# A graph-attention and expert layer on one core: the last group in pairs, the first in halves, five groups' means from x1, and the first picks on GpSimd

## The chip, the cores and the metric

The kernel runs on one core of one Trainium2 chip. The metric is device time in microseconds (us) of a whole execution. A core has TensorE (PE, matmuls and transposes), VectorE (DVE), ScalarE (ACT), GpSimd (POOL) and SyncE (SP, which here only issues transfers). PE's weight loads appear as PEld.

## The reference

64 graphs of 128 nodes with 128 features go through two stages.

```python
# stage 1, each graph (the adjacency has about 1.6% ones)
n = layernorm(x);  q, k, v = relu(n @ Wq + bq), relu(n @ Wk + bk), relu(n @ Wv + bv)
att = softmax((q @ k.T) * adj - 9e15 * (1 - adj))
x1 = x + relu(att @ v @ Wo + bo)
# stage 2
xl = layernorm(x1)
logits = mean(xl over the nodes) @ Wr + br          # one row per graph, 8 experts
w = softmax(logits); load = w.sum(over graphs) * 128
w = softmax(w * where(load > capacity, capacity / load, 1))
top 2 experts of each graph, their weights through a softmax
y = sum over the 2 experts of weight * (gelu(xl @ W1[e] + b1[e]) @ W2[e] + b2[e])
out = x1 + layernorm(y + xl) * gamma + beta
```

The router's `load` sums over all 64 graphs. So no expert is known before the last graph's x1, and the program is two long pipelines with a serial passage between them.

## The kernel before, in words

**Stage 1** takes 16 groups of 4 graphs (`G = 4`). The program is written out without loops: each engine has its own list of instructions and its own `step(s)`, and semaphores join the lists. The order within a list is the order in which the code writes it. In `step(s)` PE transposes the normalised x of group s into `b_t` (call it T(s)), makes the scores and the product with Wo of group s-1 (`bank_s`, `bank_w`), transposes the softmax numerators of group s-2 into `b_p`, projects q and k of group s, transposes xl of group s-4 into `b_p`, makes y of group s-2 into `b_y`, and projects v. ACT copies and applies relu and exp. DVE masks, takes row maxima, adds x1 and takes the statistics of both layer norms (`bn_stats`, `bn_aggr`). POOL turns variances to 1/sqrt (`norms`, line 403: a power), normalises x into `xn` and x1 into `xl` (line 386), and makes the mask term (line 417). SP loads x and adj, and copies every finished `xl` buffer to its place in `xl_res` (`save_xl`, line 278; for the last two groups line 319).

The router's mean over the nodes comes from `xlT_res`, the transposed xl, by a DVE reduction (line 668), and for the last group from a product with ones (line 1036). Then `mean_sum` goes through `wr_sb` (line 1044).

**The passage** (lines 565 to 600, 784 to 842 and 1036 to 1077) is a chain over 64 x 8 values: softmax, load, softmax, top 2, then `spread(b_w)`, a product with ones that puts the picked experts' numbers on one partition (line 1057), and the tables `w1_at` and `w2_at` of addresses (line 819). From these, ACT copies the first two graphs' W1 slices (line 585), and SP issues the transfers of all later slices, two per graph (`pick`, line 330), those from graph 4 on only after it has sent `bias2` to DRAM (line 344), which needs the second `spread` (into `b_t`) and a product on PE (line 1073).

**Stage 2** takes the graphs one by one: `hidden` (line 1098, 8 weight loads), gelu on ACT (line 597), `experts` two graphs later (line 1109), and the output norm on DVE and POOL. Graph b's `hidden` waits for its two W1 slices.

`keep_busy(bank, n)` (line 949) is n matmuls over ones whose result nobody reads. `WARM` holds how many stand at six places.

## Time and profile before

| | |
|---|---|
| time, median of 3 runs | 258.07 us (257.68 to 260.77) |
| the profiled execution's own time | 260.11 us |
| its span in the trace | 258.3 us |
| busy: PE, DVE, ACT, POOL | 95%, 79%, 69%, 67% |
| mean granted TensorE clock | 0.992 of full |
| T(0), first PE work on data | 8.74 us |
| T(1) | 12.83 us |
| product with Wr | 126.56 us |
| first `hidden` | 134.84 us |
| second `hidden` of group 1, from which PE does not stop | 145.19 us |
| last result written by DVE | 256.3 us |

All times on the axis count from the start of the span. A row of the timeline has its start, its length, the engine, the line of the code, what it writes and reads, and how many instructions it merges; in brackets stands the idle time before it and what ended it. One matmul in f32 leaves two records (a transpose leaves one), so "x8" is 4 matmuls.

### The profile page before, as it was taken

How to read it: one execution, taken by the hardware profiler on the slowest of the kernel's cores; microseconds unless marked ns; L12 is line 12 of the kernel's file. 1: busy time of each engine (PE TensorE's matmuls, PEld its weight loads, DVE VectorE, ACT ScalarE, POOL GpSimd, SP SyncE). 2: the span in 40 equal slices, each digit the busy share in tenths (PEclk: the TensorE clock that was granted, in tenths of full speed). 3: DMA queues.
4: the chain of work that ended last, by engine and by line, in shares of the span. 5: the costliest groups of instructions: out<-in, count | busy, mean ns of one | idle time of the engine just before them, and what ended most of it. 6: DMA issues, size and time to landing. Idle time of an engine off the chain costs nothing.

```text
span 258.3 us, 6733 instructions
## 1 busy us (share of the span) xinstructions
PE 245.0 (95%) x1790; PEld 213.1 (83%) x1790; DVE 204.5 (79%) x879; ACT 178.3 (69%) x564; POOL 173.6 (67%) x315
## 2 busy tenths in 40 slices
PE   8799999999999999988899899999999999999991
PEld 6377777777777777777778899999999999999990
DVE  3355878888888887767542499999999999999996
ACT  1368989989999999984256466666666666667960
POOL 6886499899999999648210355666556665566653
PEclk9999999999999999999989999999999999999999
DMA  6742422525252222391213766666788776757712
GB/s 189 194 116 63 128 81 80 168 86 158 87 156 79 75 78 85 97 323 53 81 42 112 241 207 219 197 220 220 241 230 241 210 233 227 229 188 224 234 45 81
DMA packets 50331, 40.15 MB, mean 155 GB/s; under 512 B 3691, under 2 KB 45766, under 8 KB 50294
## 3 DMA queue, kind: packets, MB, share of 16 engines
q1 hardware_dynamic: 48000, 35.77, 44.0%
q10 hardware_dynamic: 2198, 3.75, 5.6%
q8 instruction: 16, 0.26, 0.5%
q0 software_dynamic: 96, 0.20, 0.3%
q14 instruction: 21, 0.17, 0.2%
HBM read 14.90 MB, written 4.23 MB: 74 GB/s over the span
## 4 chain that ended last, share of the span: by engine, by line
PE 75%; DVE 8%; POOL 6%; issue 3%; DMA 3%; ACT 2%; SPq 2%; POOLq 0%; DVEq 0%; ACTq 0%
PE bank_k L1098 5%; PE bank_t L1109 5%; PE bank_q L1098 5%; PE bank_s L1109 5%; PE bank_y L1098 5%; PE bank_v L1109 5%; PE bank_w L1109 5%; PE bank_p L1098 5%; PE bank_q L1013 4%; PE bank_v L1013 4%; PE bank_k L1013 4%; PE bank_w L971 4%; PE bank_s L971 4%; PE bank_y L971 4%; PE bank_p L963 4%
## 5 line engine op out<-in xcount | busy, mean ns | idle before, releaser
L895 DVE SCALAR_TENSOR_TENSOR x_res<-xl_res,rstd,x_res 128x128 f32<-128x128 f32 x64 | 36.9, 614 | 0.3 <-issue 0.3
L450 POOL TENSOR_SCALAR z_var<-mv 128x2 f32<-128x2 f32 (+1 forms) x33 | 6.4, 193 | 37.7 <-DVE mv L880 37.4
L403 POOL TENSOR_TENSOR rstd<-ln_var,neg_half 128x8 f32<-128x8 f32 (+1 forms) x21 | 28.3, 1350 | 0.0
L386 POOL TENSOR_SCALAR xn<-x_res,neg_mean,rstd 128x128 f32<-128x128 f32 x64 | 28.0, 451 | 0.5
L442 POOL TENSOR_TENSOR x_res<-x_res,beta_bc 128x512 f32<-128x512 f32 x16 | 21.5, 1344 | 9.9 <-DVE w_bc L832 9.9
L386 POOL TENSOR_SCALAR xl<-x_res,neg_mean,rstd 128x128 f32<-128x128 f32 x60 | 26.3, 452 | 1.6
L438 POOL TENSOR_TENSOR xl_res<-xl_res,b2bc 128x512 f32<-128x512 f32 x15 | 20.3, 1350 | 10.3 <-DMA b2bc<-bias_scratch 10.3
L597 ACT ACTIVATE hT<-bank_q,w_pick 128x128 f32<-128x128 f32 x64 | 18.4, 375 | 11.3 <-PE bank_q L1098 11.3
L597 ACT ACTIVATE hT<-bank_k,w_pick 128x128 f32<-128x128 f32 x64 | 18.3, 370 | 11.2 <-PE bank_k L1098 11.2
L597 ACT ACTIVATE hT<-bank_p,w_pick 128x128 f32<-128x128 f32 x64 | 18.4, 374 | 9.9 <-PE bank_p L1098 9.9
L453 POOL TENSOR_TENSOR rstd<-z_var,neg_half 128x2 f32<-128x2 f32 (+1 forms) x33 | 23.0, 698 | 2.7
L494 ACT ACTIVATE prob<-score,neg_max 128x128 f32<-128x128 f32 x64 | 24.8, 390 | 0.0
L597 ACT ACTIVATE hT<-bank_y,w_pick 128x128 f32<-128x128 f32 x64 | 18.4, 375 | 8.8 <-PE bank_y L1098 8.8
L886 DVE SCALAR_TENSOR_TENSOR xl_res<-xl_res,mv,gamma_bc 128x128 f32<-128x128 f32 x64 | 21.8, 342 | 0.0
L504 ACT ACTIVATE bank_y<-bank_y,rden 128x128 f32<-128x128 f32 x64 | 17.9, 356 | 1.5 <-PE bank_y L971 1.5
L874 DVE BATCH_NORM_STATS2 stats<-xl_res 128x6 f32<-128x128 f32 x64 | 18.1, 283 | 0.1
L971 PE MATMUL bank_y<-vw,probT 128*128 128x128 f32 x128 | 17.1, 276 | 1.2 <-DVE x_res L692 1.2
L1098 PE MATMUL bank_k<-xlT_res,w_pick 128*128 128x128 f32 x128 | 17.0, 276 | 0.9 <-DMA w_pick<-w_sb 0.9
L971 PEld LDWEIGHTS bank_y<-vw,probT 128*128 128x128 f32 x128 | 15.7, 192 | 2.5 <-ACT probT L528 1.4
L1098 PE MATMUL bank_q<-xlT_res,w_pick 128*128 128x128 f32 x128 | 17.0, 276 | 0.4 <-DMA w_pick<-w_sb 0.4
L971 PE MATMUL bank_w<-wo_sb,vT 128*128 128x128 f32 x128 | 17.1, 277 | 0.3 <-ACT vT L485 0.3
L1013 PE MATMUL bank_q<-xnT,wq_sb 128*128 128x512 f32 x32 | 16.5, 597 | 0.7 <-ACT xnT L521 0.7
(147 smaller groups left out, 683.3 us busy)
## 6 DMA issues: line engine op xcount, KB each, us to landing
w_pick<-w_sb SPq DMA_DIRECT2D x124, 129.0 KB, 2.6
x_res<-in_x SPq DMA_DIRECT2D x16, 256.0 KB, 3.6
adj_sb<-in_adj SPq DMA_DIRECT2D x16, 256.0 KB, 3.2
xl_res<-xl SPq DMA_DIRECT2D x16, 256.0 KB, 2.3
out<-x_res SPq DMA_DIRECT2D x15, 256.0 KB, 2.9
b2bc<-bias_scratch ACTq DMA_DIRECT2D x14, 256.0 KB, 3.7
w_sb<-in_L_ffn_W SPq DMA_DIRECT2D x1, 1024.0 KB, 5.9
b2bc<-bias_scratch SPq DMA_DIRECT2D x1, 256.0 KB, 4.3
```

Source lines behind the costliest of these rows:

```text
L386: op = nc.gpsimd.tensor_scalar(dst[:, j * D:(j + 1) * D], graph(x_res, g * G + j), neg_mean[:, par, at:at + 1], rstd[:, par, at:at + 1], A ...
L403: nc.gpsimd.tensor_tensor(rstd[:, par, lo:hi], ln_var[:, par, lo:hi], neg_half[:, lo:hi], ALU.pow).then_inc(ln_ready, 1)
L442: nc.gpsimd.tensor_tensor(by_graph(group(x_res, g)), by_graph(group(x_res, g)), repeat(beta_bc[:, :], G), ALU.add).then_inc(shifted, 1)
L453: nc.gpsimd.tensor_tensor(rstd[:, par, cut], z_var[:, par, cut], neg_half[:, cut], ALU.pow).then_inc(z_rstd_ready, 1)
L494: last = nc.scalar.activation(prob[:, j * P:(j + 1) * P], score[:, j * P:(j + 1) * P], ACT.Exp, scale=-1.0, bias=neg_max[:, par, j:j + 1], ...
L597: last = nc.scalar.activation(hT[:, j, at:at + P], h_banks[j][:, at:at + P], ACT.Gelu, bias=w1_pick[:, b % PICKS, k, FF + f:FF + f + 1])
L886: vec.scalar_tensor_tensor(graph(xl_res, b), graph(xl_res, b), mv[:, b // G % 2, b % G, 0:1], gamma_bc[:, :], ALU.subtract, ALU.mult).then ...
L895: vec.scalar_tensor_tensor(graph(x_res, b), graph(xl_res, b), rstd[:, b // G % 2, b % G:b % G + 1], graph(x_res, b), ALU.mult, ALU.add).th ...
L971: op = nc.tensor.matmul(dst[:, cut], left[:, cut], right[:, cut] if right.shape[-1] == GD else right, start=True, stop=True)
L1013: nc.tensor.matmul(dst[:, :], w[:, :], xnT[:, :], start=True, stop=True).then_inc(done, 1)
L1098: op = nc.tensor.matmul(h_banks[j][:, at:at + P], w1_pick[:, b % PICKS, k, f * P:(f + 1) * P], graph(xlT_res, b), start=True, stop=True)
L1109: op = nc.tensor.matmul(y_banks[j][:, k * D:(k + 1) * D], hT[:, j, (k * FC + f) * P:(k * FC + f + 1) * P], w2_sb[:, bass.ds(at[k] + f * D, ...
```

## The change

- **Group 0 by halves.** x of group 0 comes as two transfers of 128 KB. DVE, not POOL, normalises it, two graphs at a time; T, q, k and v run on halves of 256 columns. Half of group 1 is normalised by DVE too. The transpose of the bias rows moves behind the first half's projections. The weights of q, k and v are loaded from ACT's queue instead of POOL's. adj of group 1 is loaded after x of group 2.
- **xl without copies.** POOL writes xl straight into `xl_res`; the 16 copies by SP are gone, and with them their waits on POOL and SP.
- **The last five groups (`LATE = GROUPS - 5`).** Their means come from x1: a product of x1 with 1/sqrt of the variance, one column per graph (`node_sums`). Instead of subtracting the mean, the router uses Wr with its column means taken out (`wr_centred`). The DVE reductions over xlT of these groups are gone, and their xl is made and transposed later, off the router's chain: by POOL for groups 11, 12 and 15, by ACT for 13 and 14.
- **The last group by pairs.** Scores, mask, maxima, exp, transposes and y of group 15 run by pairs of graphs in banks of their own. x1 of group 13 is added by POOL, of group 14 by DVE with the scaling in the same instruction.
- **The picks of graphs 0 and 1** are POOL copies, from a small table `first_at` that DVE writes right after the top 2. PE runs `hidden` of both before the second `spread` and the bias products.
- **`WARM`** goes from (9, 11, 4, 3, 1, 1) to (5, 3, 2, 2, 2, 1); the last value is no longer used.

```diff
-WARM = (9, 11, 4, 3, 1, 1)
+WARM = (5, 3, 2, 2, 2, 1)
...
-    LATE = GROUPS - 2
+    LATE = GROUPS - 5
...
# POOL, the drain behind step 15
+            pool.wait_ge(rel_ready, a + 1)
+            nc.gpsimd.tensor_tensor(group(x_res, a), group(x_res, a), xnT[:, :], ALU.add
+                                    ).then_inc(x1_ready, 1)
+            late_normalise(LATE + 1)
+            late_norms(a)
+            late_shifts(a)
+            late_norms(b)
+            late_norms(c)
+            late_shifts(b)
+            late_normalise(c)
...
+            pool.wait_ge(first_ready, 1)
+            for b in range(FIRST):
+                at = first_places(mybir.EngineType.Pool, b)
+                for k in range(TOP):
+                    op = nc.gpsimd.tensor_copy(w1_pick[:, b, k, :], w1_sb[:, bass.ds(at[k], W1C)])
+                op.then_inc(first_picked, 1)
...
# ACT, behind the router's first exp
+            keep_xlT(GROUPS - 3)
+            normalise(GROUPS - 2)
+            keep_xlT(GROUPS - 2)
             keep_xlT(GROUPS - 1)
...
# DVE, the first groups
+            stats_of(0, low, first_stats)
...
+            normalise(0, low, first_xn)
...
+            mean_var(1, range(G), ln_mv_ready)
+            bias_columns()
+            dve.wait_ge(ln_ready, 2)
+            normalise(1, low, half_xn)
...
# PE, group 0
+                pe.wait_ge(first_xn, 1)
+                halves(0, first_T)
+                pe.wait_ge(q_w_in, 16)
+                pe.wait_ge(first_xnT, 1)
+                half_of(wq_sb, b_q, 0)
...
# PE, the means
+                for j in range(G):
+                    at = h * G + j
+                    op = nc.tensor.matmul(b_v[:, at:at + 1], graph(x_res, g * G + j),
+                                          late_rstd[:, h, j:j + 1], start=True, stop=True)
...
-            nc.tensor.matmul(b_s[0:GRAPHS, 0:E], mean_sum[:, :], wr_sb[:, :], start=True,
-                             stop=True).then_inc(route_pe, 1)
+            nc.tensor.matmul(b_s[0:GRAPHS, 0:E], mean_sum[:, :], wr_centred[:, :],
+                             start=True, stop=True).then_inc(route_pe, 1)
...
```

How the lists move. First PE's list at the program's start, before:

```order
L949 MATMUL bank_p<-ones 128x256 x9
L956 MATMUL bank_t<-ident,bias_rows 128x19
L963 MATMUL bank_t<-ident,xn 128x128 x4
L1013 MATMUL bank_q<-xnT,wq_sb 128x512
L1013 MATMUL bank_k<-xnT,wk_sb 128x512
L1013 MATMUL bank_v<-xnT,wv_sb 128x512
```

and in the change, where lines 1205 and 1211 are the halves of group 0:

```order
L1177 MATMUL bank_p<-ones 128x256 x5
L1205 MATMUL bank_t<-ident,xn 128x128 x2
L1211 MATMUL bank_q<-xnT,wq_sb 128x256
L1205 MATMUL bank_t<-ident,xn 128x128 x2
L1211 MATMUL bank_k<-xnT,wk_sb 128x256
L1211 MATMUL bank_v<-xnT,wv_sb 128x256
L1226 MATMUL bank_y<-ident,bias_rows 128x19
L1211 MATMUL bank_q<-xnT,wq_sb 128x256
L1211 MATMUL bank_k<-xnT,wk_sb 128x256
L1211 MATMUL bank_v<-xnT,wv_sb 128x256
```

The bias rows stand behind the first half's three projections, and 4 of 9 matmuls over ones are gone.

Next PE's list between the last group's y and the first `hidden`, before (the last group's mean is line 1036, the product with Wr line 1044, `spread` line 1057):

```order
L949 MATMUL bank_v<-ones 128x256 x11
L963 MATMUL bank_p<-ident,xl 128x128 x4
L1036 MATMUL bank_w<-ones,xl 128x1 x4
L1044 MATMUL bank_s<-wr_sb,mean_sum 64x8
L963 MATMUL bank_t<-ident,xl 128x128 x4
L949 MATMUL bank_v<-ones 128x256
L1049 MATMUL bank_s<-rt,r 64x8
L949 MATMUL bank_v<-ones 128x256 x4
L1057 MATMUL bank_w<-picked_diag,ones 128x128
L949 MATMUL bank_v<-ones 128x256 x3
L1057 MATMUL bank_t<-picked_diag,ones 128x128
```

and in the change (`node_sums` is line 1316, the product with Wr line 1360, `spread` line 1376, `hidden` line 1416):

```order
L1177 MATMUL bank_y<-ones 128x256 x2
L1316 MATMUL bank_v<-late_rstd,x_res 128x1 x4
L1360 MATMUL bank_s<-wr_centred,mean_sum 64x8
L1186 MATMUL bank_w<-ident,xl_res 128x128 x4
L1364 MATMUL bank_s<-rt,r 64x8
L1186 MATMUL bank_p<-ident,xl_res 128x128 x4
L1186 MATMUL bank_q<-ident,xl_res 128x128 x4
L1177 MATMUL bank_y<-ones 128x256 x2
L1376 MATMUL bank_w<-picked_diag,ones 128x128
L1177 MATMUL bank_y<-ones 128x256 x2
L1416 MATMUL bank_q<-xlT_res,w_pick 128x128 x4
L1416 MATMUL bank_k<-xlT_res,w_pick 128x128 x4
```

Three groups' transposes of xl stand between the product with Wr and the first `spread` where one stood, and both `hidden` stand ahead of the second `spread`.

Last, the end of POOL's drain in the change (449 is `late_normalise` of group 15, 547 the picks, of which there are four, 526 the shift). Before, the two memsets and the shift followed straight on the last `norms`:

```order
L459 TENSOR_TENSOR late_shift<-late_neg_mean,late_rstd 128x4
L449 TENSOR_SCALAR xl_res<-x_res,late_neg_mean,late_rstd 128x128 x4
L514 MEMSET picked_diag 128x256
L515 MEMSET denseT 128x64
L269 TENSOR_LOAD first_at
L547 ISA
L547 COPY w_pick<-w_sb 128x258
...
L526 TENSOR_TENSOR x_res<-x_res,beta_bc 128x512
```

POOL's four copies of 258 columns stand in its list behind the last `late_normalise` and ahead of the shift.

## Rows read from the trace of the kernel before

**Rows 1.** Windows by stage: length, busy us per engine, granted clock, DMA share, GB/s.
```profile
0.00:12.83 12.83, 9.67 (x30) 6.33 (x30) 4.44 (x30) 3.25 (x4) 9.39 (x27) 1.00 0.69 191
12.83:109.90 97.07, 96.66 (x607) 73.05 (x607) 76.83 (x392) 85.96 (x255) 83.39 (x168) 1.00 0.34 103
109.90:126.56 16.66, 13.99 (x89) 11.94 (x88) 11.77 (x49) 8.94 (x29) 10.46 (x24) 1.00 0.51 164
...
145.19:251.60 106.41, 106.41 (x952) 106.41 (x953) 99.23 (x353) 70.12 (x244) 66.73 (x90) 1.00 0.68 211
```
**Rows 2.** Timeline of the start, 0 to 18 us.
```profile
1.24 6.10 PE L949 MATMUL bank_p<-ones 128*128 128x256 f32 x18 [1.24 <-POOL neg_half L369]
3.70 0.87 DVE L653 BATCH_NORM_STATS2 stats<-x_res 128x6 f32<-128x128 f32 x4 [3.70 <-DMA x_res<-in_x]
...
6.84 1.75 POOL L386 TENSOR_SCALAR xn<-x_res,neg_mean,rstd 128x128 f32<-128x128 f32 x4
...
8.98 0.38 DVE L739 BATCH_NORM_AGGREGATE mv<-stats 128x2 f32<-128x6 f32 x4 [1.19 <-DMA x_res<-in_x]
...
12.83 0.66 PE L963 MATMUL bank_t<-ident,xn 128*128 128x128 f32 x4
```
**Rows 3.** Timeline of the drain, 110 to 127 us.
```profile
111.37 0.70 DVE L709 TENSOR_TENSOR bank_s<-bank_s,adj_sb 128x512 f32<-128x512 f32 x1
...
117.93 1.13 PE L971 MATMUL bank_y<-vw,probT 128*128 128x128 f32 x8 [1.15 <-DVE x_res L692]
...
119.48 4.91 PE L949 MATMUL bank_v<-ones 128*128 128x256 f32 x22
...
121.88 0.38 DVE L739 BATCH_NORM_AGGREGATE mv<-stats 128x2 f32<-128x6 f32 x4
...
124.08 1.12 DVE L756 TENSOR_SCALAR xl<-x_res,neg_mean,rstd 128x128 f32<-128x128 f32 x4 [1.83 <-POOL rstd L403]
...
125.25 1.05 PE L1036 MATMUL bank_w<-ones,xl 128*128 128x1 f32 x8 [0.43 <-DVE xl L756]
```
**Rows 4.** Windows around the fall of the granted clock.
```profile
124.00:128.00 4.00, 3.29 (x24) 2.46 (x22) 2.94 (x12) 1.41 (x4) 0.40 (x3) 1.00 0.26 100
128.00:131.50 3.50, 3.50 (x10) 2.86 (x11) 1.82 (x12) 1.78 (x6) 0.00 (x0) 0.51 0.00 0
```
**Rows 5.** Timeline of the passage, 128 to 137 us.
```profile
128.10 3.66 PE L949 MATMUL bank_v<-ones 128*128 128x256 f32 x8
...
129.62 0.28 DVE L807 TENSOR_TENSOR picked_diag<-ident,picked 64x128 f32<-64x128 f32 x1
...
131.60 0.39 PE L1057 MATMUL bank_w<-picked_diag,ones 128*128 128x128 f32 x2
...
132.94 1.34 ACT L585 ACTIVATE w_pick<-w_sb 128x258 f32 x4 [1.00 <-DVE w_at L819]
...
136.30 0.28 DVE L838 COPY bias<-bank_y 64x128 f32<-64x128 f32 x1 [1.67 <-PE bank_y L1073]
```
**Rows 6.** The chain that ended last, 137 to 146 us: start, length, what.
```profile
137.80 0.49 SPq L330
...
139.06 1.81 SPq L330
...
141.00 4.16 DMA w_pick<-w_sb
```
**Rows 7.** Groups of instructions by form: count, busy us, mean ns.
```profile
L386 POOL TENSOR_SCALAR xn<-x_res,neg_mean,rstd 128x128 f32<-128x128 f32 x64 | 28.0, 451 | 0.5
L453 POOL TENSOR_TENSOR rstd<-z_var,neg_half 128x2 f32<-128x2 f32 x31 | 21.9, 708 | 2.6
L438 POOL TENSOR_TENSOR xl_res<-xl_res,b2bc 128x512 f32<-128x512 f32 x15 | 20.3, 1350 | 10.3 <-DMA b2bc<-bias_scratch 10.3
L403 POOL TENSOR_TENSOR rstd<-ln_var,neg_half 128x4 f32<-128x4 f32 x10 | 10.2, 1022 | 0.0
L417 POOL TENSOR_SCALAR neg_mask<-adj_sb 128x512 f32<-128x512 f32 x16 | 9.9, 619 | 1.3
```

More of the change, by code:

```diff
@@ L1017, in step @@
                 project(wk_sb, b_k, k_in_psum, k_ready)
[L1018 to L1019 removed]
+                if live(s - 4) and s - 4 < LATE:
+                    pe.wait_ge(xl_ready, s - 3)
+                    pe.wait_ge(probT_ready, s - 1)
+                    wait(pe, xlT_ready, s - 4)
+                    transposes(b_p, group(xl_res, s - 4), xlT_in_psum)
                 g = s - 2
@@ L1038, in _, with pair @@
-            op.then_inc(mean_in_psum, 1)
-            pe.wait_ge(mean_done, GROUPS)
+            run_steps(pe, step, 0, 6, 16, GROUPS)
+            last = GROUPS - 1
+            pe.wait_ge(q_ready, last + 1)
+            pe.wait_ge(k_ready, last + 1)
+            pe.wait_ge(max_ready, last)
+            pe.wait_ge(xnT_ready, last + 1)
+            def pair(n, dst, left, right, done):
+                for j in range(G // 2):
+                    cut = slice((n * G // 2 + j) * P, (n * G // 2 + j + 1) * P)
+                    op = nc.tensor.matmul(dst[:, j * P:(j + 1) * P], left[:, cut], right[:, cut],
+                                          start=True, stop=True)
+                op.then_inc(done, 1)
@@ new lines, in transpose_xl @@
+            def transpose_xl(g, ready, count):
+                pe.wait_ge(ready, count)
+                if g >= LATE + 2:
+                    pe.wait_ge(xlT_ready, g - 1)
+                transposes(xlT_bank(g), group(xl_res, g), xlT_in_psum)
+            pe.wait_ge(probT_ready, last)
+            products(b_q, probT, vw[:, (last - 1) % 2, :], y_in_psum)
+            node_sums(LATE)
+            node_sums(LATE + 1)
+            for n in range(2):
+                pe.wait_ge(last_prob, (n + 1) * G // 2)
+                for j in range(G // 2):
+                    at = n * G // 2 + j
+                    op = nc.tensor.transpose(T_banks[n][:, j * P:(j + 1) * P],
+                                             last_probs[:, at * P:(at + 1) * P], ident[:, :])
+                op.then_inc(last_T, 1)
@@ new lines, in _ @@
+            pe.wait_ge(vw_ready, last + 1)
+            pe.wait_ge(late_w_in, 16 * 5)
+            nc.tensor.matmul(b_w[:, 0:E], ones[:, 0:P], wr_sb[:, :], start=True, stop=True
+                             ).then_inc(wr_sums_in_psum, 1)
+            for n in range(2):
+                pe.wait_ge(last_probT, n + 1)
+                pair(n, out_banks[n], probT, vw[:, last % 2, :], last_y)
+            pe.wait_ge(wr_ready, 1)
+            transpose_xl(LATE, xl_ready, LATE + 1)
+            transpose_xl(LATE + 1, xl_ready, LATE + 2)
```

514 lines of the change are left out of this document (358 added, 156 removed).

## Prediction

> **What bounds the kernel now.** I read the windows by stage first, then the timeline at the seams between stages, then the chain that ended last, then prices by form. The reader is to see in the windows [rows 1] that from T(1) at 12.83 us to the last group's scores at 109.90 PE is busy 96.66 of 97.07 us, and from 145.19 to 251.60 it never stops (106.41 of 106.41). In both stretches a change on another engine is worth nothing, and this one leaves PE's work per group there as it is. What is left is three passages: the start (12.83 us), the drain up to the product with Wr (109.90 to 126.56, 16.66 us, PE busy 13.99 of which much is matmuls over ones), and the router up to 145.19 (18.6 us). The change has to earn its time there.
>
> **The start.** Now x of group 0 lands at 3.70, DVE takes 0.87 for its statistics, POOL raises four columns in 1.02 [rows 7] and normalises four graphs in 1.75, and T(0) waits for it [rows 2]. T(1), which begins the PE-bound stretch, is late because the aggregation of group 1 stands until 8.98 behind a wait for x of group 2 (1.19 us idle [rows 2]), then POOL takes 1.6 for variance, mean and power and 1.75 for xn. After the change, in DVE's order: first half in at about 3.1 (it can't be later than 3.70, by which both halves are in), statistics and aggregation of both halves until 4.6, two graphs normalised at 5.1 to 5.65 once POOL's power of two columns (0.71, rows 7) is done, two statistics, two normalised, two statistics, and the aggregation of group 1 ready at 7.6, no longer behind group 2's load. POOL then needs 0.2 + 0.2 + 1.02 and gaps to 9.3, and its two graphs of group 1 take 2 x 0.45 [rows 7] to 10.2. T(1) starts at 10.35; PE has by then made group 0's halves, which end near 9.7. That is 12.83 - 10.35 = 2.5 us. T(2) gets tight: xn of group 2 is ready at about 15.5 where PE would take it at 14.8, but the scores of group 1 behind it wait longer still for ACT, so I count 0.1. The start gives **2.4**. What is late next is POOL's power for group 1. Weights on ACT's queue, adj of group 1 behind x of group 2, and the bias rows cost nothing as long as they land before 8; that cover is thin for the bias rows, the last that ACT sends, and a microsecond late there is a microsecond on q of group 0, of which 0.7 is covered.
>
> **xl without copies** takes 16 transfers of 256 KB off DMA engines that are busy 0.34 in stage 1 [rows 1] and that nobody waits for. Hidden, worth 0. If POOL's waits for these copies had been real, PE's 96.66 of 97.07 would not be there.
>
> **The drain.** PE loses the transpose of xl of group 11 in step 15: 0.44, so the scores of group 15 start at 109.46. From there:
> - DVE's mask is not tied to it: it follows group 14's exp and starts at about 110.95 (before 111.37 [rows 3]), because ACT gets v 0.44 earlier. Two half masks and four maxima end at 112.95.
> - ACT relus group 13 into SBUF, copies probT, then runs the four exps from 112.5 to 114.05, where before it also had xlT copies ahead.
> - PE: transposes and Wo product to 112.2, y of group 14 to 113.5, node sums of groups 11 and 12 at 0.95 each (4 matmuls of one column took 1.05 [rows 3]) to 115.3, transposes of group 15, and y by pairs from 116.15 to 117.05. Before, y began at 117.93 [rows 3].
> - POOL adds x1 of group 13 (512 columns, two inputs: 1.35 [rows 7]) from 112.0, so DVE's statistics of it end at 115.1. Nobody on the path waits.
> - DVE: x1 of group 14 in four instructions to 117.75, its statistics and aggregation to 119.15, then each pair of group 15 (0.35 to add, 0.45 statistics) to 120.95, aggregation 121.4. The last aggregation was at 121.88 [rows 3], so the pairs alone gain only 0.5: DVE takes the place of PE and ACT.
> - Then POOL 0.2 + 1.02 to 122.85. Gone is DVE's xl (1.12 [rows 3]); the product with ones (1.05) becomes the node sum of group 15 (0.95, the bare pace of 8 weight loads). By this chain Wr would start at 124.25.
> - PE's own list says a little later: transposes of xl to 117.95, eight matmuls over ones at 0.43 each (22 records took 4.91 [rows 3], two a matmul) between three node sums at 0.95: 117.95 + 1.3 + 0.95 + 1.3 + 0.95 + 0.87 + 0.95 = 124.3, with the copy **124.6**.
> So Wr starts 126.56 - 124.6 = **1.95** us earlier, counted without the start.
>
> **The router.** Up to the diagonal nothing changes: 129.62 - 126.56 = 3.06 [rows 5], plus 0.15 for `first_at`. But now PE holds `spread` until three transposes of xl are through, and they wait for ACT: exp, copy of group 13, xl of group 14 (four of 258 columns took 1.34 [rows 5], four of 128 then about 1.15), ends 127.45. Then 2 x 0.44 + 2 x 0.43, and `spread` at 129.3, that is Wr + 4.7. Before it came at Wr + 4.7 too, because four matmuls over ones took 3.66 us at the low clock [rows 4, 5]. No gain. Both `hidden` now run (130.5 to 132.3) while DVE and ACT make the weights (diagonal at 131.9), so the second `spread`, the transpose and the product with b2 follow at once, and the bias copy ends at 134.4 instead of 136.58 [rows 5]: Wr + 9.8 against Wr + 10.0. Gain **0.2**.
> The price of a POOL copy of 258 columns stands in no row. From below 0.45 (128 columns with two operands per row), from above 1.35 (512 columns, two tensors); 512 columns with one input took 0.62 [rows 7], the nearest form, so I take 0.5. With 0.7 for each load of addresses, as ACT's pick came 0.5 after the table [rows 5], graph 1's slices are there at 130.6, 0.8 before PE asks. At 1.35 they come at 134, and since `spread` now stands behind `hidden` of graph 1, all is 2.9 later.
>
> **From the bias copy to the second `hidden` of group 1.** The chain [rows 6] is SP's alone: bias to DRAM, then the picks of graphs 4 and 5 with one issue of 1.81 instead of 0.49, and a landing of 4.16. 136.58 to 145.19 is 8.6 us, which no edit shortens; PE waits there before and after. I keep 8.6.
>
> **Sum.** 2.4 + 1.95 + 0.2 = 4.55 us. The profiled execution took 260.11, 2.0 more than the median, so it would take 255.6; against the median, 258.07 - 4.55 = **253.5**, 1.8% less. About 2%, 5.2 us, is what counts here as a difference from no change.
>
> **The rivals.**
> 1. *SP's long issue is not there, or falls elsewhere.* It is one of a few among 124 picks and nothing in the code makes it, so another layout of the lists may move it. Then the picks of graph 5 are issued 1.3 earlier and land with less beside them; PE's own work allows at most 1.9. Time 252.0. For it: 0.49 beside 1.81 in the same line [rows 6]. Against: transfers in the same place and order.
> 2. *The clock falls inside the drain.* From 128.0 to 131.5 it is at 1.2 GHz (0.51), after 4 us in which PE was busy 3.29 but with one-column sums and few wide matmuls [rows 4]. The change has such a mixture at 113.5 to 116, and 8 instead of 11 matmuls over ones after it. One such fall costs half of 3.5 where PE is on the path: 1.7 in the drain, 1.1 before `spread`. Time 255.2 to 256.3. Against it: PE's list there has fewer gaps than now. The Trainium skill, "TensorE: Matmul & The Clock Gate", in its part 1 on the clock gate, says that the throttled state is the default and activity releases it, which speaks against taking such matmuls out; this trace agrees in so far as the fall came after the thinnest stretch of PE.
> 3. *POOL's copies gate*, as above: 256.4.
> 4. *The start gives little*, with 5 matmuls over ones where 9 took 6.10 [rows 2]: PE at 1.2 GHz until about 10, or the bias rows late. Loses 1.5 to 2: 255.3.
> 5. *Slower than before: the clock stays low from y of group 15 to the first `hidden`.* PE's list there holds 13.3 us of work at full speed and PE sets the time in about 8; doubled, they cost 8: 261.5. It decides from 4.55 us of doubled path work on. Against it: the one low stretch in the trace ends after 3.5 us though PE only ran matmuls over ones.
> That the change does not do what it says I exclude for the lists; their order is shown above.
>
> **The numbers.** Chances: forecast 0.45 (own range 252.2 to 254.8, of which two fifths lie below 252.9), rival 1 0.20, rival 2 0.20, rival 3 0.08, rival 4 0.05, rival 5 0.02. Below 252.9 (2%): 0.45 x 0.4 + 0.20 x 0.9 = 0.36. Slower by 2% is rival 5's tail and what I have not seen, 0.02. The rest 0.62. The range takes in rival 1 with half a microsecond more and rivals 2 to 4: 250.9 to 256.6.
>
> **What would show it.** T(1) near 10.4; the last aggregation at 121.4 - 2.4 = 119.0; Wr at 122.2; `spread` at 126.9; bias copy ended at 132.0; PE without stops from 138.2 on, and 106.4 us of it. The granted clock between 111 and 130. A POOL copy near 0.5. I am wrong if POOL's picks end later than PE's demand, if T(1) comes after 11.5, or if Wr moves by less than 3.5 in all.

## The result and the profile after

| | before | after |
|---|---|---|
| median, 18 runs each on the same chip | 258.81 us (257.68 to 260.77) | 257.08 us (255.40 to 258.59) |
| ratio | | 0.9914, 95% interval 0.989 to 0.9937 |
| profiled execution, its span | 260.11, 258.3 | 257.23, 255.4 |
| mean granted clock | 0.992 | 0.985 |

0.9% faster: clear of the noise by the interval, but under the 2% that the prediction counts as a difference. The forecast of 253.5 was 3.6 us too low, and the result lies above the range. In all tables a median is over all runs of a kernel, and a ratio leaves out the slow ones, those more than 1.5% above its fastest (five, in e2, e7, e11 and e15).

The windows by stage, cut at the events of [rows 1] (columns as there; the third is scores of group 15 to Wr, the fourth to the end of the bias copy, the fifth to the second `hidden` of group 1):

```profile
0.00:10.71 10.71, 8.19 (x28) 5.79 (x28) 5.03 (x27) 2.86 (x5) 5.33 (x19) 1.00 0.66 178
10.71:107.28 96.57, 96.41 (x604) 72.70 (x604) 78.03 (x402) 86.00 (x255) 82.53 (x166) 1.00 0.33 95
107.28:123.70 16.42, 15.75 (x107) 14.62 (x105) 8.75 (x47) 9.37 (x31) 10.87 (x24) 0.90 0.01 1
123.70:134.77 11.07, 8.77 (x50) 7.38 (x51) 4.71 (x29) 7.70 (x22) 2.27 (x5) 0.85 0.14 48
134.77:142.15 7.38, 6.40 (x56) 6.02 (x55) 2.84 (x10) 3.42 (x12) 0.48 (x1) 1.00 0.50 154
142.15:248.70 106.55, 106.55 (x953) 106.54 (x954) 99.44 (x355) 69.94 (x244) 66.77 (x90) 1.00 0.69 212
```

Against the profile before: start -2.12, stage 1 -0.50, drain -0.24, Wr to bias copy +1.05 (10.02 before), bias copy to second `hidden` -1.23 (8.61 before), from there to the end of the span +0.16: together -2.88, the difference of the spans. The start came, the PE-bound stretches are as they were. The drain with stage 1 gave 0.74 of the 1.95 that were forecast, and the passage cost 1.05 where 0.2 was forecast as a gain: 2.5 us are missing there, half of them made good by the 1.23 behind the bias copy, which the forecast did not have. Of these six windows just these two have a clock column below 1. (The clock records of the profile begin at 5.24, so the 1.00 of the first window says nothing of the time before: until then one record of a matmul over ones took 631 ns, at 5.23 it took 390.) Finer windows there:

```profile
111.00:114.47 3.47, 3.34 (x31) 3.25 (x30) 2.39 (x14) 1.73 (x7) 3.06 (x8) 1.00 0.02 5
114.47:117.88 3.41, 3.41 (x15) 3.15 (x14) 3.24 (x17) 2.82 (x8) 1.60 (x4) 0.50 0.01 2
117.88:120.00 2.12, 2.12 (x15) 1.99 (x14) 0.36 (x4) 1.10 (x3) 1.51 (x4) 1.00 0.00 0
...
124.00:128.12 4.12, 2.17 (x16) 1.82 (x17) 2.03 (x14) 3.04 (x9) 0.45 (x2) 1.00 0.00 0
128.12:131.53 3.41, 3.41 (x11) 2.82 (x11) 1.35 (x9) 2.07 (x6) 1.04 (x3) 0.50 0.00 0
```

Two stretches at 1.2 GHz where [rows 4] show one. The first comes behind 3.5 us in which PE was busy 3.34, the second behind 4.1 us in which it was busy 2.17. The timeline of the drain and of the passage:

```profile
113.70 0.71 PE L1296 MATMUL bank_k<-vw,probT 128*128 128x128 f32 x4
...
114.90 1.06 PE L1186 MATMUL bank_w<-ident,xl_res 128*128 128x128 f32 x4
...
116.61 2.10 PE L1177 MATMUL bank_y<-ones 128*128 128x256 f32 x6
...
117.86 0.38 DVE L873 BATCH_NORM_AGGREGATE late_mv<-stats 128x2 f32<-128x6 f32 x4
...
118.60 1.02 POOL L439 TENSOR_TENSOR late_rstd<-late_var,neg_half 128x4 f32<-128x4 f32 x1
...
122.48 0.95 PE L1316 MATMUL bank_v<-late_rstd,x_res 128*128 128x1 f32 x8
...
125.04 0.28 PE L1364 MATMUL bank_s<-rt,r 64*64 64x8 f32 x2 [0.46 <-DVE r L1016]
125.11 1.63 ACT L695 ACTIVATE xl_res<-x_res,late_shift,late_rstd 128x128 f32<-128x128 f32 x4
...
126.80 0.66 PE L1186 MATMUL bank_p<-ident,xl_res 128*128 128x128 f32 x4 [1.48 <-ACT xl_res L695]
...
126.83 0.28 DVE L1036 TENSOR_TENSOR picked_diag<-ident,picked 64x128 f32<-64x128 f32 x1
...
127.67 1.52 POOL L547 COPY w_pick<-w_sb 128x258 f32 x4 [5.51 <-DVE first_at L1026]
127.72 1.52 PE L1177 MATMUL bank_y<-ones 128*128 128x256 f32 x4
129.04 0.64 PE L1376 MATMUL bank_w<-picked_diag,ones 128*128 128x128 f32 x2
```

The reader is to see two things. 1/sqrt of group 15 is there at 119.62, but PE's list reaches its node sum only at 122.48: 2.9 us in which nothing but PE's own list is late. And `picked_diag` is ready at 127.11, while `spread` starts at 129.04, behind transposes that waited for ACT's xl of group 14 and behind matmuls over ones.

### The profile page after: what moved, and what is told of

Same layout as the page of the kernel before. It is cut to its first block, busy times and chain, and to the rows that moved or that the text cites. A ratio compares the mean times of both kernels' runs of the same rounds, so it can differ in the third digit from the quotient of the medians.

```text
span 255.4 us, 6741 instructions
## 1 busy us (share of the span) xinstructions
PE 243.1 (95%) x1798; PEld 213.9 (84%) x1798; DVE 203.3 (80%) x883; ACT 179.3 (70%) x567; POOL 170.6 (67%) x310
## 4 chain that ended last, share of the span: by engine, by line
PE 83%; DVE 5%; ACT 3%; DMA 3%; issue 2%; POOL 2%; SPq 1%; DVEq 0%; POOLq 0%; ACTq 0%
PE bank_k L1416 6%; PE bank_q L1416 5%; PE bank_t L1427 5%; PE bank_w L1194 5%; PE bank_y L1416 5%; PE bank_v L1427 5%; PE bank_s L1427 5%; PE bank_w L1427 5%; PE bank_p L1416 5%; PE bank_p L1186 5%; PE bank_s L1194 5%; PE bank_q L1266 4%; PE bank_k L1266 4%; PE bank_y L1194 4%; PE bank_v L1266 4%; PE bank_y L1177 3%
## 5 line engine op out<-in xcount | busy, mean ns | idle before, releaser
L412 POOL TENSOR_SCALAR xn<-x_res,neg_mean,rstd 128x128 f32<-128x128 f32 x58 | 25.2, 449 | 0.4
L589 ACT ACTIVATE prob<-score,neg_max 128x128 f32<-128x128 f32 x60 | 23.2, 389 | 0.0
L429 POOL TENSOR_TENSOR rstd<-ln_var,neg_half 128x8 f32<-128x8 f32 (+1 forms) x15 | 22.2, 1479 | 0.0
L412 POOL TENSOR_SCALAR xl_res<-x_res,neg_mean,rstd 128x128 f32<-128x128 f32 x44 | 19.1, 447 | 1.2
L1416 PE MATMUL bank_y<-xlT_res,w_pick 128*128 128x128 f32 x128 | 17.0, 276 | 0.0
L1416 PE MATMUL bank_p<-xlT_res,w_pick 128*128 128x128 f32 x128 | 16.9, 275 | 0.0
L1416 PEld LDWEIGHTS bank_q<-xlT_res,w_pick 128*128 128x128 f32 x128 | 16.0, 195 | 0.6 <-DMA w_pick<-w_sb 0.5
L1416 PEld LDWEIGHTS bank_k<-xlT_res,w_pick 128*128 128x128 f32 x128 | 15.6, 192 | 0.9 <-DMA w_pick<-w_sb 0.9
```

The costliest lines, as they stand in the source:

```text
L412: op = nc.gpsimd.tensor_scalar(dst[:, j * D:(j + 1) * D], graph(x_res, g * G + j), neg_mean[:, par, at:at + 1], rstd[:, par, at:at + 1], A ...
L429: nc.gpsimd.tensor_tensor(rstd[:, par, lo:hi], ln_var[:, par, lo:hi], neg_half[:, lo:hi], ALU.pow).then_inc(ln_ready, 1)
L589: last = nc.scalar.activation(prob[:, j * P:(j + 1) * P], score[:, j * P:(j + 1) * P], ACT.Exp, scale=-1.0, bias=neg_max[:, par, j:j + 1], ...
L1416: op = nc.tensor.matmul(h_banks[j][:, at:at + P], w1_pick[:, b % PICKS, k, f * P:(f + 1) * P], graph(xlT_res, b), start=True, stop=True)
```

## The experiments

Stages from each run's profile, in us (T(1); T(1) to Wr; Wr to the end of the bias copy; from there to the second `hidden` of group 1; the rest), and where between T(1) and that `hidden` the clock stood at 1.2 GHz. The ratio is to the kernel before, on the same chip. Medians of different sets come from different chips; the kernel before gave 258.17 to 258.81 beside them, so they compare to about half a microsecond.

| run | median | ratio (95%) | T(1) | to Wr | to bias | to `hidden` | rest | at 1.2 GHz |
|---|---|---|---|---|---|---|---|---|
| before | 258.81 | | 12.83 | 113.73 | 10.02 | 8.61 | 113.1 | 128.1-131.5 |
| after | 257.08 | 0.991 (0.989-0.994) | 10.71 | 112.99 | 11.07 | 7.38 | 113.3 | 114.5-117.9, 128.1-131.5 |
| e1 | 256.83 | 0.991 (0.987-0.994) | 10.64 | 111.32 | 12.12 | 7.66 | 113.2 | 123.8-130.6 |
| e2 | 256.83 | 0.995 (0.991-0.998) | 10.53 | 110.28 | 11.47 | 6.91 | 113.5 | 114.0-117.4, 120.8-127.6 |
| e3 | 256.78 | 0.992 (0.989-0.996) | 10.65 | 111.58 | 11.00 | 7.18 | 113.2 | 125.2-128.7 |
| e4 | 257.78 | 0.997 (0.994-1.001) | 10.55 | 111.33 | 12.43 | 7.65 | 113.2 | 123.7-133.9 |
| e6 | 263.66 | 1.022 (1.016-1.027) | 18.28 | 111.48 | 9.40 | 5.97 | 114.7 | none |
| e7 | 258.30 | 0.998 (0.994-1.002) | 13.31 | 111.38 | 11.00 | 7.68 | 113.4 | 127.7-131.1 |
| e8 | 254.49 | 0.986 (0.981-0.991) | 10.66 | 111.58 | 8.76 | 7.51 | 113.2 | none |
| e9 | 258.46 | 1.002 (0.998-1.005) | 15.43 | 111.58 | 11.21 | 5.97 | 114.6 | 127.5-134.4 |
| e10 | 255.68 | 0.990 (0.986-0.994) | 10.58 | 111.57 | 9.90 | 7.59 | 113.2 | 124.7-128.1 |
| e11 | 260.05 | 1.005 (1.001-1.008) | 10.69 | 111.47 | 12.86 | 7.67 | 113.7 | 126.3-129.8 |
| e12 (before) | 260.11, one run | | 13.38 | 113.70 | 9.88 | 6.86 | 114.5 | 128.2-131.6 |
| e13 | 255.29 | 0.986 (0.981-0.991) | 10.63 | 111.65 | 11.02 | 5.96 | 114.3 | 122.4-129.2 |
| e14 (before) | 257.45 | 0.996 (0.993-0.999) | 12.51 | 113.61 | 8.49 | 6.86 | 114.0 | none |
| e15 | 254.94 | 0.985 (0.979-0.991) | 12.14 | 111.47 | 8.76 | 7.52 | 113.2 | none (7.6-11.0 in the start) |

e5 is in the text only; its start is 7 us late. Profiles show one execution, medians many: where the two differ, both are given. The mean clock of a run covers its whole span, and with it a stretch at 1.2 GHz at the end in which PE has nothing left to do: in e8 from 248.35 to the end, which makes 0.993 out of a profile with no fall in the table. So a difference of up to 0.007 between two means may be nothing but that.

**e1_control**, the changed kernel again.

> The changed kernel once more, unchanged, as the measure for the others of this set. 257.1 us and 0.991 of the kernel before, a granted clock of 1.2 GHz in two stretches of 3.4 us: one from about 114.5, behind the sums over the nodes of groups 11 and 12, and one from about 128.1, around the first product that spreads the picks.

One stretch of 6.8 us, not two of 3.4, and in another place. Its windows (Wr at 121.96):

```profile
107.20:121.96 14.76, 14.09 (x107) 13.15 (x106) 8.76 (x47) 9.09 (x31) 10.75 (x24) 1.00 0.01 2
121.96:134.08 12.12, 9.82 (x50) 8.32 (x51) 4.76 (x29) 7.83 (x22) 2.43 (x7) 0.72 0.13 44
```

The same program makes T(1) to Wr in 111.32 at full clock and in 112.99 with a fall in the drain: a fall there costs 1.67. Where the clock falls is not the program's alone.

**e2_no_ones_in_drain**

```diff
-WARM = (5, 3, 2, 2, 2, 1)
+WARM = (5, 0, 0, 2, 2, 1)
```

> The eight matmuls over ones between y of group 15 and the product with Wr are left out. Theory A, PE's own list is what is late in the drain: 1/sqrt of group 15 is there at 119.62, so the last sum over the nodes runs from about 119.7 and Wr at 120.9 instead of 123.70, 2.8 us sooner; what follows is as now, 254.5 to 255 us. Theory B, the matmuls over ones are paid back in clock: without them the stretches at 1.2 GHz grow or move into the passage behind Wr, and from Wr to the bias copy it takes 12.5 or more instead of 11.07; 256 us or more.

Each theory is right for a part. Wr comes at 120.81, as A said, with the last sum now behind the data:

```profile
116.75 2.14 PE L1316 MATMUL bank_v<-late_rstd,x_res 128*128 128x1 f32 x16
119.49 1.05 PE L1316 MATMUL bank_v<-late_rstd,x_res 128*128 128x1 f32 x8 [0.60 <-POOL late_rstd L439]
```

But the clock is at 1.2 GHz for 10.2 us of the profile instead of 6.8, and the twelve runs have a mean clock of 0.967 to 0.976 against 0.981 to 0.991 in e1; the median is that of e1, 256.83, where A said at most 255. (This profile, 254.48, is of the fastest of the twelve.) So in the profile the matmuls over ones cost what theory A says, and by medians and clocks they pay it back, as theory B says. B's own number did not come: the passage took 11.47, not 12.5.

**e3_ones_earlier**

```diff
             node_sums(LATE)
+            keep_busy(b_y, WARM[1])
             node_sums(LATE + 1)
...
-            pe.wait_ge(rel_ready, last - 1)
-            keep_busy(b_y, WARM[1])
             node_sums(last - 2)
```

> Three of the matmuls over ones move from behind y of group 15 to between the node sums of groups 11 and 12, where PE's work is thinnest. Theory A, PE thin in front of 114.5 brings the first fall of the clock: it does not come now; the y pairs start 1.2 us later, DVE's last aggregation ends at about 119.4, 1/sqrt at 120.8, and Wr is at about 122.0 instead of 123.70; 255.4 us. Theory B, the fall has another cause: it comes in the same place, Wr is not sooner and the time is 257 to 258.

The profile has no fall in the drain and Wr at 122.23, near A's 122.0. But e1's drain had none either, and the median did not move (256.78 against 256.83). A is not borne out: by itself this move is worth nothing that the medians show.

**e4_xl_behind_spread**

```diff
+            spread(b_w, TOP, 12)
             transpose_xl(last - 1, act_xl_ready, 2)
             pe.wait_ge(x1_ready, last)
             transpose_xl(last, xl_ready, LATE + 3)
-            keep_busy(b_y, WARM[3])
-            pe.wait_ge(xlT_ready, last - 1)
-            spread(b_w, TOP, 12)
-            keep_busy(b_y, WARM[4])
```

> The transposes of xl of groups 14 and 15 (and ACT's copies of them) move behind the first product that spreads the picks, in place of its four matmuls over ones. Theory A, the product waits for ACT through the transposes: it now starts at 127.2 instead of 129.04, w1_at and w2_at are there 1.8 sooner, hidden of graph 0 is held by ACT's copies to about 130.2, and the bias copy ends at about 133.3 instead of 134.77; 255.6 us. Theory B, the second stretch at 1.2 GHz sets this passage: with less for PE to do it comes sooner or is longer, and the bias copy ends at 134.5 or later; 256.8 to 257.5.

```profile
125.43 0.77 PE L1372 MATMUL bank_w<-picked_diag,ones 128*128 128x128 f32 x2 [1.94 <-DVE picked_diag L1036]
...
128.59 2.07 PE L1414 MATMUL bank_q<-xlT_res,w_pick 128*128 128x128 f32 x8 [0.69 <-ACT xlT_res L606]
130.46 1.91 PE L1414 MATMUL bank_k<-xlT_res,w_pick 128*128 128x128 f32 x8
```

`spread` did come 1.8 sooner behind Wr (3.55 against 5.34). With PE idle 1.94 in front of it and no matmuls over ones, the clock stayed at 1.2 GHz for 10.2 us and both `hidden` took 2 us instead of the 1.05 that they take at full clock (e8). The bias copy is at Wr + 12.43, at 134.31, between the 133.3 of A and the 134.5 of B, though Wr came 1.8 sooner than both assumed; the median is above B's range. Theory B. A shorter list for PE made the kernel slower.

**e8_dense** is e3 with three matmuls over ones where PE waits for ACT, in place of the two behind the transposes.

```diff
-WARM = (5, 3, 2, 2, 2, 1)
+WARM = (5, 3, 2, 3, 2, 1)
...
+            keep_busy(b_y, WARM[3])
             transpose_xl(last - 1, act_xl_ready, 2)
             pe.wait_ge(x1_ready, last)
             transpose_xl(last, xl_ready, LATE + 3)
-            keep_busy(b_y, WARM[3])
```

> As e3_ones_earlier, and three matmuls over ones stand where PE waits for ACT's xl of group 14 (1.48 idle), in place of the two behind the transposes. Theory A, the clock falls where PE is thin: the stretch at 1.2 GHz near the product with Wr is shorter or gone, the transposes of groups 14 and 15 take 0.87 together, spread starts at Wr + 4.1 instead of Wr + 5.3 to 6.6, the bias copy ends at Wr + 9.5 instead of + 11.1 to + 12.1; 255.0 us. Theory B, the clock falls whatever PE does there: spread at Wr + 5.5 or later, 256.8 us.

```profile
123.78 1.56 PE L1177 MATMUL bank_y<-ones 128*128 128x256 f32 x6
125.34 0.65 PE L1186 MATMUL bank_p<-ident,xl_res 128*128 128x128 f32 x4
125.83 0.60 PE L1186 MATMUL bank_q<-ident,xl_res 128*128 128x128 f32 x4
126.26 0.39 PE L1375 MATMUL bank_w<-picked_diag,ones 128*128 128x128 f32 x2
```

```profile
122.24:131.00 8.76, 7.79 (x52) 6.41 (x53) 4.91 (x29) 7.14 (x21) 3.65 (x9) 1.00 0.16 53
```

`spread` at Wr + 4.02, the bias copy at Wr + 8.76, no fall, 254.49 us: theory A, and better than it said. Five of its six runs lie below all 18 of the changed kernel. The hole filled does not rule a fall out, though: e9 and e13 below have the same list there, and their profiles show one (11.21 and 11.02), each behind 4 us in which PE was busy 3.73. Mean clocks of e8's six runs are 0.988 to 0.999, of the changed kernel's 18 runs 0.975 to 0.992, further apart than the end of the span can make: falls become rarer. Why they come where they come stays open.

**e10_no_fill** is e8 without those three (`WARM[3] = 0`).

> e8_dense without the three matmuls over ones that stand where PE waits for ACT's xl of group 14. Theory A, e8_dense gained because PE had no hole there and kept 2.4 GHz: now the stretch at 1.2 GHz comes back between 123 and 134, the bias copy ends at Wr + 10.5 or later instead of + 8.8, 256.0 us. Theory B, it gained because no matmuls over ones stood between the transposes and spread any more: the bias copy ends at Wr + 8.8 and the time is that of e8_dense, 254.5 us.

```profile
125.25 1.12 PE L1186 MATMUL bank_p<-ident,xl_res 128*128 128x128 f32 x4 [1.48 <-ACT xl_res L695]
126.16 1.06 PE L1186 MATMUL bank_q<-ident,xl_res 128*128 128x128 f32 x4
```

The hole and the fall are back, and the bias copy is at Wr + 9.90: between A and B. By the medians the order (no ones between the transposes and `spread`) is worth about half of e8's gain over e3, 256.78 to 255.68, and the filled hole the other half, 255.68 to 254.49; the intervals overlap. The mean clocks go with it: 0.977 to 0.990 here, 0.988 to 0.999 in e8.

**e15_fill_only** is the changed kernel with e8's filled hole and without e3's move.

> The changed kernel with only the passage filled: three matmuls over ones stand where PE waits for ACT's xl of group 14, in place of the two behind the transposes, and the drain is as in the change. Theory A, both places lose clock on their own: the drain's stretch at 1.2 GHz still comes in part of the runs and costs 1.7 there, 255.3 us, between e8_dense (254.49) and the change (256.8 to 257.1). Theory B, the passage is all: 254.5 us, and no stretch in the drain.

254.94 lies between the two theories, and its profile has no stretch in the drain. With e3, which alone gave nothing, it says that the passage makes most of the gain. But its six runs have mean clocks of 0.977 to 0.994, below e8's, so some falls are left, and whether they are the drain's is open. Its profile shows that the start is not safe either:

```profile
0.00:12.14 12.14, 9.12 (x27) 6.62 (x28) 5.26 (x28) 2.71 (x5) 5.88 (x20) 0.86 0.65 182
7.60:11.00 3.40, 3.40 (x10) 2.33 (x9) 0.82 (x8) 0.38 (x1) 2.58 (x6) 0.50 0.70 205
```

**e7_start_whole**: load order, `first_projections`, DVE's normalisation and ACT's weight loads replaced by the start of before, `WARM[0] = 9`.

```diff
-            first_norms(slice(0, G // 2), first_mv, first_var, first_rstd)
-            first_norms(slice(G // 2, G), ln_mv_ready, ln_var_ready, ln_ready)
-            norms(-1)
-            for s in range(0, GROUPS):
+            for s in range(-2, GROUPS):
...
```

> The changed kernel with the start of the kernel before (group 0 whole, normalised by GpSimd, weights from GpSimd's queue, adj of both groups ahead of x of group 2, nine matmuls over ones). The start is 2.1 us of the change by the profiles: T(1) at 12.7 to 12.9 instead of 10.6 to 10.7, and 259.0 us. If another engine took the gain back in stage 1 (group 2's x or xn), T(1) moves by 2.1 but the last v product of stage 1 by less, and the time is 258 or less.

T(1) at 13.31 (the kernel before had 12.83 and, in e12, 13.38) and T(1) to Wr 111.38, as in e1: the start is worth 2.1 to 2.7 in the profile and nothing takes it back in stage 1. The median, 258.30, is under the 259.0 that was expected: it moved by 1.2 to 1.5 only. That less is lost to falls behind a later start is possible (mean clock 0.988 in the middle against 0.983 and 0.984 for the changed kernel), but this is within what the end of the span makes, and not shown.

**e11_picks_by_act**: POOL's four copies replaced by ACT's, behind `preload_act_table(ACT.Gelu)` and `experts_ready`, as before the change.

```diff
-                    op = nc.gpsimd.tensor_copy(w1_pick[:, b, k, :], w1_sb[:, bass.ds(at[k], W1C)])
+                    op = nc.scalar.activation(w1_pick[:, b, k, :],
+                                              w1_sb[:, bass.ds(at[b * TOP + k], W1C)], ACT.Copy)
```

> The changed kernel with the W1 slices of graphs 0 and 1 copied by ACT again, from w1_at and behind its table load, PE's order as in the change. Theory A, PE's order (both hidden ahead of the second spread) lives on GpSimd's copies: ACT is through with its table load at 131.9, with the four copies at 134.2; both hidden end at 135.2, the bias copy at 136.9 instead of 134.8, 259.2 us. Theory B, the passage waits for something else by then, 257.0 to 257.5.

```profile
128.16 1.82 PE L1178 MATMUL bank_y<-ones 128*128 128x256 f32 x4
131.52 1.13 PE L1417 MATMUL bank_q<-xlT_res,w_pick 128*128 128x128 f32 x8 [1.54 <-ACT w_pick L719]
```

The first `hidden` comes at 131.52, 9.4 behind Wr where it was 7.5, and waits 1.54 for ACT; the bias copy is at Wr + 12.86, and the median is 3.2 above e1's. Theory A: GpSimd's copies carry the new order.

**e5_before_list_shifted, e6_after_list_shifted.** Now the long issue of [rows 6]. PE's own instructions come in 16 reads of 16 KB on a queue of their own, each 0.9 to 1.9 us on one DMA engine. In the profile after, from 136.2 to 137.6:

```profile
q1 hardware_dynamic: 137, 0.13, 26.1%
q8 instruction: 1, 0.02, 4.8%
```

Such a read begins at 136.34 and ends at 137.41, and SP's issue of 136.61 ends at 137.81. Both kernels got 80 instructions more at the head of PE's list, which move every read ahead by 80 instructions:

```diff
+            for _ in range(160):
+                pe.wait_ge(const_ready, 0)
             pe.wait_ge(const_ready, 1)
```

(two waits share one instruction)

> The kernel before with 80 instructions more at the head of PE's list (waits for a count of 0, over before the first matmul), so that the 16 KB read of PE's own instructions that stands at 138.85 (1.63 us on one DMA engine) comes 80 instructions sooner, at about 134. Theory A, this read is why SP's issue of 139.06 took 1.81 instead of 0.49 and its data 4.16: both go, the second hidden of group 1 starts at about 143.2 instead of 145.19, and the runs, which lie in two heaps (257.05 to 258.2 and 258.5 to 260.0), keep the lower one alone: 257.3 us. Theory B, the issue is long for another cause, its place in the queue: it stays at 1.2 to 1.8, the runs stay in two heaps, 258.2 us or more.

> The same 80 instructions in the changed kernel: the 16 KB read of 136.34 (1.07 us), beside which SP's issue took 1.20, comes at about 131.5, ahead of every pick. Theory A: the issues are 0.5 each, from the end of the bias copy to the second hidden of group 1 it takes 6.7 instead of 7.4 to 7.7, 256.2 us. Theory B: 7.4 or more, as now, and 257 us.

The edit cost 7 us at the start (ones from 9.44 instead of 1.23, about 0.1 for each of the 80), so the times say nothing. The stages do: the reads now come at 138.12 and 135.56, beside the very first pick and ahead of those of graphs 4 and 5. These take 0.49 to 0.52, and the second `hidden` of group 1 comes 6.86 (before) and 5.97 (after) behind the bias copy, in the latter without waiting. Theory A on the mechanism. The first picks, issued in the last 0.4 to 0.5 us of the read, took 0.50 and 0.55: these two were not held up, though they overlap it.

e6 also has the passage of the changed kernel at full clock, hole included (PE busy 7.09 of 9.40), the only one of its profiles:

```profile
129.76:139.16 9.40, 7.09 (x50) 6.11 (x51) 4.86 (x29) 7.37 (x22) 2.42 (x7) 1.00 0.13 44
```

**e12_before_again.**

> The kernel before once more, for a second profile: its 18 runs lay in two heaps, 257.0 to 258.2 and 258.4 to 260.4, and the profile that the prediction rests on fell in the upper one (260.11). In the lower heap the part from the bias copy to the second hidden of group 1 should be 6.9 to 7.5 instead of 8.61, with the read of PE's instructions beside another issue, and all else the same; if instead a stretch at 1.2 GHz is what differs, the part from Wr to the bias copy is 1 to 2 us shorter than 10.02.

It too fell in the upper heap (span 258.3), with the same fall of the clock. The read stands at 138.61 (1.03) and stretches another issue, 138.79, to 1.24; the second `hidden` comes after 6.86. But the `hidden` behind it now waits, so that the rest takes 1.4 more, and with T(1) 0.55 later the span is the same. The lower heap was not caught.

**e9_dense_shifted** is e8 with the same shift by matmuls: three of the five over ones at the start replaced.

```diff
+            for j in range(13):
+                nc.tensor.matmul(b_p[:, j:j + 1], ones[:, 0:P], ones[:, 0:1], start=True, stop=True)
```

> e8_dense with three of the five matmuls over ones at the start exchanged for 13 of one column, 40 PE instructions more in all. A matmul of one column with its two weight loads took 0.24 at full speed in the sums over the nodes, so T(0) stays within 0.5 us of 6.3. The 16 KB read of PE's instructions, which stood at the end of the bias copy + 2.4 in e8_dense and beside which SP's issue took 1.29, comes 3 us sooner, ahead of the picks. Theory A: all issues at 0.5, from the end of the bias copy to the second hidden of group 1 6.2 to 6.7 instead of 7.5, 253.6 us. Theory B, a weaker start: PE comes out of 1.2 GHz later than 5.2 and T(1) is over 11.2, the gain is gone, 254.5 or more.

```profile
3.09 5.55 PE L1183 MATMUL bank_p<-ones 128*128 128x1 f32 x26
8.50 0.67 PE L1207 MATMUL bank_t<-ident,xn 128*128 128x128 f32 x2
9.73 1.19 PE L1213 MATMUL bank_q<-xnT,wq_sb 128*128 128x256 f32 x2 [0.56 <-ACT xnT L614]
```

The issues for graphs 4 and 5 are at 0.5 and the `hidden` comes after 5.97, but theory B takes the time: a one-column matmul took 0.43, PE was still at 1.2 GHz in group 0's projections, and T(1) came at 15.43.

**e13_dense_halves, e14_before_halves** move the read without a cost: the matmuls over ones at the start and in the drain of e8 and of before are written as twice as many of 128 columns.

```diff
-                nc.tensor.matmul(dst[:, 0:2 * P], ones[:, 0:P], ones[:, 0:2 * P], start=True,
-                                 stop=True)
+                nc.tensor.matmul(dst[:, 0:P], ones[:, 0:P], ones[:, 0:P], start=True, stop=True)
```

> e8_dense with 13 of its matmuls over ones of 256 columns (5 at the start, 8 in the drain) written as 26 of 128 columns: the same column work, 52 PE instructions more. Theory A: the 16 KB read of PE's instructions comes 3 to 4 us sooner, before the end of the bias copy; SP's issues of the picks of graphs 4 and 5 take 0.5 each, and from the end of the bias copy to the second hidden of group 1 it takes 6.0 to 6.4 instead of 7.5; with T(1) at 10.7 as now, 253.3 us. Theory B: the long issue stays or shows elsewhere on the path, 254.5 us.

> The kernel before with 20 of its matmuls over ones (9 at the start, 11 in the drain) written as 40 of 128 columns, 80 PE instructions more. Theory A, the read beside the picks makes part of the 8.61 us: the read comes at about 134, from the end of the bias copy to the second hidden of group 1 it takes 6.9 instead of 6.9 to 8.6, and the median falls by about 1, to 257.3. Theory B, the two heaps of the kernel before have nothing to do with it: both are still there, 2 us apart, and the median stays at 258.3.

The chain that ended last in e13, and then PE's next stop:

```profile
134.51 0.49 SPq L358
...
135.14 0.52 SPq L358
...
135.78 0.52 SPq L358
...
136.43 0.52 SPq L358
...
138.50 3.67 DMA w_pick<-w_sb
```

```profile
142.22 1.16 PE L1420 MATMUL bank_p<-xlT_res,w_pick 128*128 128x128 f32 x8 [1.00 <-DMA w_pick<-w_sb]
```

Bias copy to second `hidden` fell from 7.51 (e8) to 5.96. Then graph 6 stands 1.00 where it did not before, so "the rest" grew from 113.2 to 114.3 and only 0.5 of the 1.5 is left. The profile also has a fall in the passage. The median (255.29) is not below e8's; with 6 runs each and the same ratio, no difference is shown. In before, the upper heap is gone: all 12 runs lie from 257.01 to 258.57, where the kernel before gave 257.02 to 260.22 beside them, and the median is 1.2 lower. But that profile also has no fall of the clock (Wr to bias copy 8.49 against 9.88 and 10.02):

```profile
126.12 0.28 PE L1049 MATMUL bank_s<-wr_sb,mean_sum 128*64 128x8 f32 x2 [0.26 <-DVE mean_sum L664]
...
129.52 0.49 PE L1062 MATMUL bank_w<-picked_diag,ones 128*128 128x128 f32 x2
...
134.33 0.28 DVE L838 COPY bias<-bank_y 64x128 f32<-64x128 f32 x1 [1.67 <-PE bank_y L1078]
```

The runs of the kernel before that stand beside the experiments, 84 in all, point to the clock for the top of the heap: the 28 of 259 us and more all have a mean clock of 0.994 or less, and the 16 of 0.998 and more lie at 257.05 to 258.86. What part the read has is open.

## Why the prediction was wrong, point by point

- **The start, 2.4.** Right. 2.12 by the profiles, 2.67 by e7 against e1. T(1) at 10.64 to 10.71 where 10.35 was forecast; the first half of x landed at 3.63, not 3.1.
- **xl without copies, 0.** Not tested alone; stage 1 lost only the 0.44 of one transpose group (0.50 measured).
- **The drain, 1.95.** The mechanism and the size were right at full clock: T(1) to Wr should fall from 113.73 to 111.8 and took 111.3 to 111.7 in the profiles without a fall there. That DVE's chain would be level with PE's list was wrong in detail: DVE and POOL were 0.8 sooner than I had them (119.62 against 120.45), and PE's list alone set the end, as e2 shows by bringing Wr to 120.81. The profiled execution lost 1.67 of it to a fall of the clock, which I had priced at 1.7, as a rival.
- **The router, 0.2: this step failed.** It set the passage before with its fall of the clock (10.0) against the passage after without one (Wr + 9.8), on the argument of rival 2 that PE's list has fewer gaps than before. It has more: PE waits 1.48 for ACT and 0.46 for DVE in front of `spread`, and was busy 2.17 of 4.12 us ahead of the fall, where [rows 4] have 3.29 of 4.00. Of nine profiles of the changed kernel and its variants with that hole unfilled (after, e1 to e4, e6, e7, e10, e11) eight have a stretch at 1.2 GHz in the passage, and there it took 9.9 to 12.9. I had priced this fall at 1.1 and given it, with the drain's, 0.20. Where the list of the passage is the unchanged one (after, e1, e2, e3, e7), it costs 1.6 to 2.7 over the 9.40 of e6, and it is the rule.
- **Like against like, the router's term has the wrong sign.** At full clock in both it is 8.49 before (e14) and 9.40 after (e6), 0.9 longer; with one stretch of 3.4 us in both, 9.88 to 10.02 and 11.00 to 11.07, about 1 longer. At full clock `spread` comes at Wr + 3.4 before and Wr + 4.9 after, since it stands behind transposes that wait for ACT. Even e8, at 8.76, only comes near the passage of before. The forecast had `spread` at Wr + 4.7 in both, but in before that was the low clock's doing.
- **ACT's xl** of group 14: 0.41 each, 1.63 together, for the 1.15 that I scaled down from 258 columns [rows 5]. That put the transposes at 126.80 and made half a microsecond of the hole of 1.48.
- **Bias copy to second `hidden`, 8.6 unchanged.** Wrong in kind. Part of it was a read of PE's instructions that falls where the count of PE's instructions puts it, and any edit of PE's list moves it. Here it fell on a shorter read, 7.4 to 7.7. This is rival 1's mechanism in a weaker form than its 6.7: 1.23 shorter, which covered up as much of the router's loss, and which the forecast did not have.
- **Rival 2's support.** The prediction says that the fall of before came after PE's thinnest stretch, 3.29 of 4.00. It did not: from 7 to 11 us PE was busy 2.08, from 115 to 119 it was busy 2.85, and no fall followed either. In the profile after, the fall in the drain followed on 3.34 of 3.47. So how busy PE was just before does not settle whether the clock falls.
- **The base.** I took the median of three runs, 258.07; over 18 it is 258.81. And the profile that the sum was read from lay 1.3 above that, the one after 0.15 above its own. So profiles differ by 2.9 and medians by 1.7.
- **Rival 3 (GpSimd's copies gate)** was wrong: 0.38 a copy, done at 129.2, PE asks at 131.2. Rival 4 did not come in the profile after, but e15 shows its fall. Rival 5 did not come.

The 3.6 by which the forecast was too low are thus 0.7 for the base, 1.7 between its 4.55 and the 2.88 of the profiles (router 1.25, drain 1.2 and start 0.3 short, less the 1.2 behind the bias copy, and 0.2 for the rest), and 1.15 because the profile of before was a long run and the one after was not.

At full clock the stages of the change add up to 10.65 + 111.4 + 9.4 + 7.5 + 113.2 = 252.2, and before, with 8.49 (e14) in place of its 10.02, to 256.8. That the 4.6 between them are near the 4.55 of the forecast is luck: the start and the drain give 2.2 and 2.3, the router costs 0.9, and the stretch behind the bias copy gives 1.1 that was not forecast. Both kernels lose to falls of the clock, before one in the passage of both its profiles, the change one or two, in part longer ones. e8, with the matmuls over ones in other places, comes to 254.49: 0.986 of before (0.981 to 0.991).

## What to carry to other kernels

Where engines hand small pieces to each other, a matmul over ones belongs where PE waits, not between its work and what the next engine needs: in the hole it cost nothing here and made falls of the clock rarer (e8 against e10), behind the work it cost its length. Price such a passage at both clocks, before and after alike, and take the low one as the likely one if PE is idle for a large part of it. When a wait for one transfer is shortened, look at the next transfer of the same queue before the gain is booked.
